# A two-layer graph kernel: one diagonal block's column moved from the closing groups into the last row's step

## The edit

In the last step (k = 15) block (14,14) is now a column event beside block (15,15), a "CU"; (15,15) was a "U" of its own, spread over both halves. The closing group 7 keeps only the pair (14,15), (15,15). Since that group has no second pair, its turn comes after its first, right behind the W product of the group before. On VectorE the column add of the second group in order now comes ahead of the normalising of the first. Nothing else is changed; the number of loads is the same.

```diff
 # step_events(k)
     pairs = [("C", m, k - 1) for m in range((k + 1) // 2)][::-1] if k - 1 < DEFER else []
+    if k == NB - 1:
+        pairs = [("C", NB // 2 - 1, k - 1)]
     if pairs and k % 2:
         pairs[0] = ("CU",) + pairs[0][1:] + ((band or wide).pop()[1],)

 # closing_groups(m)
-    return [[(i, j) for i in (2 * m, 2 * m + 1) if i <= j] for j in range(max(DEFER, 2 * m), NB)]
+    return [[(i, j) for i in (2 * m, 2 * m + 1) if i <= j] for j in range(max(DEFER, 2 * m if m < NB // 2 - 1 else NB - 1), NB)]

 # VectorE, closing stage
             for q in range(PAIRS):
-                if q >= 1:
+                if q >= 2:
                     normalise(q - 1)
                 close_columns(q)
+                if q == 1:
+                    normalise(0)
                 if q >= 1:
                     finish(q - 1)

 # TensorE, closing stage
                     if q >= 1 and ended == 1:
                         times_w(q - 1)
-                    if ended == 2:
+                    if ended == min(2, len(closing_groups(m))):
                         turn_x1(q)
```

## What the kernel has to compute

```python
x_drop = x * (u >= 0.1) / 0.9
x = layernorm(x + adj @ x_drop)                    # layer 1

deg = clip(adj.sum(axis=1) + 1, 1)                 # layer 2
h = (adj @ x + x) / deg
out = relu(concat([x, h], axis=1) @ W + b)
out = out / max(norm(out, axis=1), 1e-12)
x = layernorm(x + out)
```

## The kernel as it stood

| | before |
|---|---|
| median of 3 runs | 956.59 us (956.54 to 956.79) |
| profiled execution, its own time | 956.73 us |
| its span | 954.9 us, granted TensorE clock 0.991 |
| TensorE matmuls busy | 913.1 us (96%) |
| VectorE busy | 181.4 us (19%) |
| ScalarE busy | 87.6 us (9%) |
| HBM read | 350.36 MB, mean 369 GB/s with the writes |

### Its profile

The page is one execution under the profiler, slowest core; times in us unless marked ns, Lnnn a source line. Parts: engine busy times, 40 slices in busy tenths (PEclk is TensorE's granted clock), DMA queues, the critical chain, the costliest instruction groups (busy, mean ns, idle before and its releaser), DMA issues.

```text
span 954.9 us, 10874 instructions
## 1 busy us (share of the span) xinstructions
PE 913.1 (96%) x4736; PEld 424.3 (44%) x4736; DVE 181.4 (19%) x418; ACT 87.6 (9%) x233; POOL 28.7 (3%) x73
## 2 busy tenths in 40 slices
PE   4679999999999999999999999999999999999993
PEld 1123333434456665444444444444444444445551
DVE  2210022312202202020201100100101101026665
ACT  2101100000000000000000000000000001015552
POOL 1000000000000000000000000000000000000000
PEclk9999999999999999999999999999999999999997
DMA  9999999999999999999999989899899987889960
GB/s 362 421 421 420 421 421 422 419 420 416 417 420 373 411 382 375 397 387 350 423 348 396 392 324 422 300 366 422 305 359 422 346 306 253 306 325 421 420 248 33
DMA packets 50515, 353.16 MB, mean 370 GB/s; under 512 B 6180, under 2 KB 6180, under 8 KB 8228
## 3 DMA queue, kind: packets, MB, share of 16 engines
q1 hardware_dynamic: 48672, 350.25, 91.9%
q10 hardware_dynamic: 1796, 2.23, 0.6%
HBM read 350.36 MB, written 2.10 MB: 369 GB/s over the span
## 4 chain that ended last, share of the span: by engine, by line
PE 86%; DMA 11%; DVE 1%; SPq 1%; ACT 1%; issue 0%; ACTq 0%; DVEq 0%
PE psum L668 36%; PE psum L679 25%; PE psum L721 17%; DMA adj_slots<-in_adj 9%; PE psum L735 3%; PE psum L737 3%; DMA adj_slots<-in_u 2%; PE psum L769 1%; PE psum L693 1%; PE psum L784 1%; SPq L293 1%; SPq L282 0%; ACT agg L417 0%; DVE stat L600 0%; SPq L283 0%
## 5 line engine op out<-in xcount | busy, mean ns | idle before, releaser
L668 PE MATMUL psum<-adj_slots,feats 128*64 128x512 f32 x1896 | 611.4, 598 | 25.0 <-DMA adj_slots<-in_adj 13.8
L721 PE MATMUL psum<-adj_slots,feats 128*64 128x512 f32 x808 | 354.1, 592 | 0.0
L668 PEld LDWEIGHTS psum<-adj_slots,feats 128*64 128x64 f32 x1896 | 213.1, 138 | 254.6 <-issue 203.0
L679 PE MATMUL psum<-adj_slots,feats 128*64 128x512 f32 x1088 | 256.2, 592 | 0.0
L679 PEld LDWEIGHTS psum<-adj_slots,feats 128*64 128x64 f32 x1088 | 112.4, 137 | 117.1 <-issue 105.6
L721 PEld LDWEIGHTS psum<-adj_slots,feats 128*64 128x64 f32 x808 | 110.0, 137 | 83.1 <-issue 77.8
L526 DVE TENSOR_TENSOR agg<-psum,agg 128x512 f32<-128x512 f32 (+1 forms) x49 | 33.8, 691 | 364.2 <-PE psum L679 267.4
L735 PE MATMUL psum<-adj_slots,feats 128*64 128x512 f32 x152 | 68.6, 594 | 1.4 <-DMA adj_slots<-in_adj 1.3
L737 PE MATMUL psum<-adj_slots,feats 128*64 128x512 f32 x152 | 68.7, 594 | 0.0
L313 POOL TENSOR_TENSOR adj_slots<-adj_slots,ident 128x128 f32<-128x128 f32 x64 | 27.0, 454 | 814.4 <-PE psum L668 814.4
L498 DVE TENSOR_TENSOR norm_scratch<-psum,feats 128x252 f32<-128x252 f32 x16 | 6.7, 420 | 213.3 <-PE psum L693 213.3
(11 more groups left out here) (63 smaller groups left out, 213.5 us busy)
## 6 DMA issues: line engine op xcount, KB each, us to landing
adj_slots<-in_adj SPq DMA_DIRECT2D x330, 1024.0 KB, 10.1
adj_slots<-in_x SPq DMA_DIRECT2D x4, 512.0 KB, 14.6
adj_slots<-in_u SPq DMA_DIRECT2D x4, 512.0 KB, 15.2
out<-agg ACTq DMA_DIRECT2D x8, 256.0 KB, 6.3
w_par<-in_w ACTq DMA_DIRECT2D x4, 16.0 KB, 9.1
w_lead<-in_w ACTq DMA_DIRECT2D x4, 16.0 KB, 10.1
w_par<-in_b ACTq DMA_DIRECT2D x2, 0.2 KB
```

The source lines that it names most:

```text
L668: yield nc.tensor.matmul(UP[k % 2][h * D:(h + 1) * D, :], feats[:, v.j * TPB + t, 0:D], blk[:, t, :], start=not seen[h], stop=not todo[h])
L679: yield nc.tensor.matmul(bank[h * D:(h + 1) * D, :], feats[:, v.j * TPB + t, D:2 * D], blk[:, t, :], start=not seen[h], stop=last and t == ...
L721: done = nc.tensor.matmul(LOW[k % 2], feats[:, v.j * TPB + t, D:2 * D], adj_slots[:, v.slot, t, :], start=not lows, stop=lows == lows_todo ...
```

## Timing with the edit

New time over old: 1.0022, so close to no change.

| | before | after |
|---|---|---|
| median | 956.60 us (956.33 to 956.85, 12 runs) | 958.80 us (958.52 to 959.22, 12 runs) |
| ratio | | 1.0022, 95% interval 1.0015 to 1.0030 |
| profiled execution, its own time | 956.73 us | 959.22 us |
| its span | 954.9 us | 957.4 us, granted clock 0.991 |
| TensorE matmuls busy | 913.1 us | 911.4 us |

TensorE has 1.7 us less to do, and the kernel is 2.2 us slower. The lines of the new kernel lie 2 to 4 further down: the column add is now L626 and L628 (before L624 and L626), the square at the start of the normalising L587 (L585), its last operation L596 (L594), the turn L773 (L769), the W product L788 (L784).

The account below looks back on a forecast made before the run. TensorE's matmuls bound the end, until VectorE and ScalarE's normalising loop delays the third W product: TensorE's 1.7 us gain is lost in waits, plus 2.1 us; 956.6 + 2.1 = 958.7, predicted 958.6 us, range 956.3 to 959.3.

Parts of the forecast that it names:

- What TensorE saves: Removing the closing stage's lone group (14,14) saves 3.4 us; the last step grows 1.7 us; balance on TensorE alone minus 1.7 us.
- The main cause of the loss: After the first W product, VectorE and ScalarE lack slack; TensorE loses its 1.7 us gain in waits and 2.1 us more.
- The loop's delay of 2.35 us: ScalarE's square after the first normalising starts near 871.2, not 868.83, moving the third pair's add from 880.70 to 883.05.
- That the loss stays: After the third W product TensorE is the slower loop, so the 2.1 us loss stays to the end.
- The other side: Closing-stage normalising has unseen slack and TensorE waits nowhere: 956.6 - 1.7 = 954.9 us; faster by over 0.2% given 0.06.

## Review

### Why the prediction was right

The forecast was 958.6 us (its sum, 956.6 + 2.1, gives 958.7); measured were 958.8 us, slower by 2.2. The ratio of 1.0022 has an interval of 1.0015 to 1.0030: that the kernel became slower is clear, whether by more than 0.2% is not.

The main cause is that the loop of VectorE and ScalarE, which normalises the first group, holds back the third W product: with that loop cut to one tile of eight the kernel took 955.0 us instead of 958.8. The steps of the forecast one by one:

- **What TensorE saves.** The forecast said that the lone block's column takes 3.4 us out of the closing stage and that the full pair adds 1.7 us to the last step, since (15,15) had been spread over both halves. Both held. The last step takes 1.71 us more in the trace. A kernel with this last step and the closing stage of before took 958.4 us against 956.72, 1.7 us more. With VectorE's and ScalarE's first loop cut to one tile of eight, which leaves out the rest of that group's output (and with a ScalarE copy moved ahead), the closing stage up to the third W product takes 3.37 us less than before (32.42 against 35.79), and the kernel 955.0 us.
- **The main cause of the loss.** The forecast said that the two engines that normalise hand over to each other almost without slack, so that the third W product has to wait for the loop that began at the first. This is what makes the kernel slower: up to the third W product it costs TensorE 3.84 us (36.26 - 32.42 us), more than the 3.4 us that the closing stage saved. Two pauses of 1.77 and 1.62 us make up 3.39 of it; the other 0.45 us the profile doesn't show as idle. Each group's normalising takes the two engines about 11.2 us (the clipping starts at 876.24 and 887.48 in the new kernel). TensorE alone needs about 12.1 us for a full group, and loses nothing there. The short group, now with a single pair, gives TensorE its second product only 5.2 us after the first when nothing waits (861.94 to 867.18 with the loop cut short) and the third 12.1 us later, 17.3 us in all; in the new kernel the two engines have the third product's add ready 21.1 us after the first product's start (862.45 to 883.58), 3.8 us later than TensorE could use it.
- **The loop's delay of 2.35 us.** Taken from the handover of VectorE's last normalising operation to ScalarE's square, this put the add that the third product needs at 883.05; it ended at 883.58. Of the difference 0.35 us is the trace's later arrival at the last step. The product started at 883.63, forecast 883.2. The forecast named no pause at the second product, where the trace has 1.77 us, ended by ScalarE's copy of the group's own features; this changes where TensorE waits and not how long, as with that copy done earlier the third product came no sooner after the first closing matmuls (36.25 us against 36.26).
- **That the loss stays.** From the third product to the end both kernels take 73.8 us, so nothing is given back.
- **The other side**, 954.9 us if the loop had slack, is the time of the kernel whose first loop was cut short, 955.0 us; in the changed kernel the slack for it isn't there.

Two other readings are ruled out. VectorE's new order isn't the main cause: with the order of before put back, no execution took less than 958.2 us. It costs about 0.5 us of the 3.84, an estimate from the three executions of that kernel at 958.2 to 958.6 us and from its trace; its other five took 959.6 to 960.0 us, and in the one of these that was profiled TensorE's clock had fallen. Nor can the two pauses be removed one by one: with the copy that ended the first one done earlier, the first pause fell from 1.77 us to nothing and the second grew from 1.62 to 3.61; the execution profiled there took 958.9 us, four others 960.3 to 961.1.

### What to carry to other kernels

When work is taken off the engine that sets the end, look how long the stage that follows each of its groups takes on the other engines, not how busy they are: here VectorE is at 50 to 60% and a group's normalising still fills 11.2 of the 12.1 us that a full group lasts. What the shorter group saved here, 3.4 us, was waited for again by the product after next. It would have been worth something only with that much slack in the loop; no run here changes a group where there is such slack. To see whether a wait is worth removing, follow the chain past it: here the pause of 1.77 us, when removed, came back at the next product, because the chain that set the time there had started before it.

### What the hardware showed besides

TensorE's clock fell just after a pause of 3.11 us: with VectorE's old order on the changed kernel the granted clock read 0.73, 0.50 and 0.92 in the three stretches of 2 us from 870.00 on, 0.50 being 1.2 GHz. The pause ended at 870.57; the clock was still 1.00 from 870.50 to 870.75 and 0.50 from 871.00 on. The executions of that kernel split into 958.2 to 958.6 and 959.6 to 960.0 us. In the profiled execution of the kernel with ScalarE's copy moved ahead the clock stayed at 1.00 after a pause of 3.61 us, and in the changed kernel, with pauses of 1.77 and 1.62 us, it stayed at 1.00 as well. So the length of a pause alone did not decide it. That one kernel can come out either way fits the split of the times, but no kernel was profiled in both.

The Trainium skill, in "TensorE: Matmul & The Clock Gate", section "What's actually happening", describes such a gate with these two levels, which goes to the lower one when TensorE has been idle. The first of these traces agrees (0.50 after 3.11 us without a matmul); the second shows that an idle time of 3.61 us need not bring it about.
